# Two attention stages merged into one stream of head pairs, and an expert layer's second matmuls placed among its activations

## The diff under test

The two attentions become one loop over 16 pairs, or 32 heads (pairs 0 to 3: first attention, batch 0; 4 to 7: first attention, batch 1; 8 to 11 and 12 to 15: second attention, batches 0 and 1). The joint is done for each batch by itself, and its pieces are issued between those of other pairs: for batch 0 the output projection stands at step 5, the transpose and the projections at step 7; for batch 1 at steps 9 and 11. The second attention's output projection of batch 0 stands at step 13, that of batch 1 behind the loop. The values of the second attention share one PSUM bank. In the experts the second matmuls of a pair of experts stand among the first matmuls of later ones, the routing weights are written to DRAM and read back spread over the partitions by eight DMAs, and the bias and the sum of the experts are two accumulations in two banks. The filler matmuls between the attentions (`spare(0, 5)`) and the fill of the second attention's start (`spare(4, 5)`) are gone. The remaining edits renumber semaphore counts.

```diff
+        routed = nc.dram_tensor("routed", (NE, 2 * N), F32, kind="Internal").ap()
...
+
+            sp.wait_ge(sem("x_wTs"), 1)
+            sp.dma_start(routed, wT).then_inc(sem("x_routed"), 16)
+            sp.wait_ge(sem("x_routed"), 16)
+            for e in range(NE):
+                sp.dma_start(wide[64 * (e % 2):64 * (e % 2) + 64, e // 2], routed[e].partition_broadcast(64))\
+                    .then_inc(sem(f"x_wide{e // 4}"), 16)
...
-            attention(0, r_scores, r_values)
-            pe.wait_ge(sem("r_oT"), 2)
             wo = W1.of(w1t, "o").rearrange("p (g c) -> p g c", g=2)
-            for a in range(HALF):
...
+            def edge_out(b):
+
+                pe.wait_ge(sem("r_oT"), b + 1)
+                for a in range(HALF):
                     for g in range(2):
-                        last = pe.matmul(PS[:, 6, gr * D:(gr + 1) * D], opad[:, 2 * b + g, a * P:(a + 1) * P],
+                        last = pe.matmul(PS[:, 4 + b, a * D:(a + 1) * D], opad[:, 2 * b + g, a * P:(a + 1) * P],
                                          wo[:, g], start=(g == 0), stop=(g == 1))
-            last.then_inc(sem("r_out"), 1)
-            spare(0, 5)
-
-
-            to_T2(Y, PS[:, 7, 0:N], "ln_norm", 3, "turned")
-            pe.wait_ge(sem("turned_sb"), 3)
-            pe.wait_ge(sem("ld_w2"), 16)
-            for t, name in enumerate(("q", "k")):
-                for c in range(4):
-                    last = by_batch(lambda b: pair_of(4 * t, c)[:, b],
-                                    lambda r: W2.of(w2t, name)[r, c * P:(c + 1) * P], T2b)
-                    if c % 2:
-                        last.then_inc(sem("a_proj"), 1)
-            pe.wait_ge(sem("a_q"), 4)
-            for a in range(HALF):
-                for b in range(B):
-                    r = slice(64 * b, 64 * b + 64)
-                    pe.matmul(PS[:, a * B + b], T2b[r, a * P:(a + 1) * P], W2.of(w2t, "v")[r],
-                              start=True, stop=True).then_inc(sem("a_v"), 1)
+                last.then_inc(sem("r_out"), 1)
+
+            def wide_out(b):
+
+                pe.wait_ge(sem("a_oT"), 4 * b + 4)
+                for a in range(HALF):
+                    for c in range(4):
+                        last = pe.matmul(PS[:, 5 * (1 - b), a * D:(a + 1) * D], oT[:, c, b, a * P:(a + 1) * P],
+                                         wu[:, c], start=(c == 0), stop=(c == 3))
+                last.then_inc(sem("a_out"), 1)
+
+            def turn(b):
+
+                pe.wait_ge(sem("ln_norm"), 3 + b)
+                for a in range(HALF):
+                    last = pe.transpose(PS[:, 4 + b, N + a * P:N + (a + 1) * P], hs2[b][:, a], ident)
+                last.then_inc(sem("turned"), 1)
+
+            def project_qk(b, half):
+
+                for c in range(2):
+                    for t, name in enumerate(("q", "k")):
+                        r = slice(64 * t, 64 * t + 64)
+                        last = pe.matmul(PS[:, 2 * half + t, c * N:(c + 1) * N],
+                                         W2.of(w2t, name)[r, (2 * half + c) * P:(2 * half + c + 1) * P], T2[b][r],
+                                         start=True, stop=True)
+                last.then_inc(sem("a_proj"), 1)
+
+            def project_v(b, a):
+                r = slice(64 * a, 64 * a + 64)
+                pe.matmul(PS[:, 4 + b], T2[b][r, a * P:(a + 1) * P], W2.of(w2t, "v")[r],
+                          start=True, stop=True).then_inc(sem("a_v"), 1)
 
...
+                if c < 2:
+                    pe.wait_ge(sem("a_q"), 2 * b + c + 1)
+                    pe.wait_ge(sem("a_k"), 2 * b + c + 1)
                 for a in range(2):
...
+                if c == 0:
+                    pe.wait_ge(sem("a_vs"), 2 * b + 2)
+                if p >= 1:
+                    pe.wait_ge(sem("a_oT"), p)
                 for m in range(2):
                     for t in range(2):
                         h = 2 * c + t
-                        last = pe.matmul(PS[64 * t:64 * t + 64, 4 + p % 2, 0:N], v2[:, m, b, h * D:(h + 1) * D],
+                        last = pe.matmul(PS[64 * t:64 * t + 64, 4, (p % 2) * N:(p % 2 + 1) * N], v2[:, m, b, h * D:(h + 1) * D],
                                          probsT[:, (2 * p + t) % 4, m], start=(m == 0), stop=(m == 1))
                 return last
 
...
-            attention(B * H8, a_scores, a_values)
...
+            half = PAIRS // 2
+            scores = lambda p: r_scores(p) if p < half else a_scores(p - half)
+            values = lambda p: r_values(p) if p < half else a_values(p - half)
+            for p in range(-1, PAIRS + 1):
+                joint = {7: 0, 11: 1}.get(p)
+                if joint is not None:
+                    turn(joint)
+                elif p + 1 < PAIRS:
+                    if p >= 1:
+                        pe.wait_ge(sem("h_exp"), 4 * p)
+                    scores(p + 1)
+                    if p == 0:
+                        spare(4, 5)
+                if p in (5, 9):
+                    edge_out(p // 4 - 1)
+                if p == 13:
+                    wide_out(0)
+                for t in range(2):
+                    i = 2 * p + t
+                    if 0 <= p < PAIRS:
+                        pe.wait_ge(sem("h_norm"), 2 * i + 2)
+                        if i >= 2:
+                            pe.wait_ge(sem("h_pT"), i - 1)
+                        for a in range(2):
+                            for m in range(2):
+                                last = pe.transpose(PS[:, 6 + t, m * N + a * P:m * N + (a + 1) * P],
+                                                    probs[:, t, a, m * P:(m + 1) * P], ident)
+                        last.then_inc(sem("h_t"), 1)
+                    if t == 0 and joint is not None:
+                        pe.wait_ge(sem("ld_w2"), 16)
+                        pe.wait_ge(sem("turned_sb"), 3 + joint)
+                        pe.wait_ge(sem("h_exp"), 4 * p)
+                        project_qk(joint, 0)
+                    if t == 0 and p >= 1:
+                        pe.wait_ge(sem("h_pT"), 2 * p)
+                        values(p - 1).then_inc(sem("h_av"), 1)
+                    if t == 0 and joint is not None:
+                        project_v(joint, 0)
+                if joint is not None:
+                    pe.wait_ge(sem("h_exp"), 4 * p + 4)
...
+            w2x = W3.of(w3t, "w2").rearrange("p (e c) -> p e c", e=2 * NE)
+
+            def expert_in(e):
                 if e == 2:
                     pe.wait_ge(sem("x_b1s"), 1)
                 if e >= 4 and e % 2 == 0:
...
-            pe.wait_ge(sem("x_gelu"), 14)
-            for g in range(NG):
-                a, b = divmod(g, B)
-                last = pe.transpose(PS[0:NE, 4, b * N + a * P:b * N + (a + 1) * P], rt(64 + g * NE, NE), ident)
-            last.then_inc(sem("x_wT"), 1)
-
-            w2x = W3.of(w3t, "w2").rearrange("p (e c) -> p e c", e=2 * NE)
-            selE = CONST.of(cst, "experts", NE).rearrange("p (t n) -> p t n", t=4)
-            for pair in range(4):
-                for r in range(2):
-                    for ch in range(2):
+            def expert_out(pair):
+                for ch in range(2):
+                    for r in range(2):
                         e = (2 * pair + r) * 2 + ch
-                        pe.wait_ge(sem("x_gelu"), e + 1)
+                        pe.wait_ge(sem("x_gelu"), 4 * pair + 3 + ch)
                         last = pe.matmul(PS[64 * r:64 * r + 64, pair], w2x[:, e],
                                          hid[:, e].rearrange("p b n -> p (b n)"), start=(ch == 0), stop=(ch == 1))
                 last.then_inc(sem("x_y"), 1)
-                if pair == 0:
-                    pe.wait_ge(sem("x_wTs"), 1)
-                    pe.wait_ge(sem("x_gelu"), 2 * NE)
-                if pair >= 2:
-                    pe.wait_ge(sem("x_wide"), pair - 1)
-                pe.matmul(PS[:, 5 + pair % 2], selE[:, pair], wT, start=True, stop=True).then_inc(sem("x_wbc"), 1)
+
+            for e in range(6):
+                expert_in(e)
+            pe.wait_ge(sem("x_w"), 1)
             for g in range(NG):
                 a, b = divmod(g, B)
-                cols = slice(b * N + a * P, b * N + (a + 1) * P)
-                pe.matmul(PS[:, 7, g * D:(g + 1) * D], wT[:, cols], W3.of(w3t, "b2", NE), start=True, stop=False)
-                if g == 0:
-                    pe.wait_ge(sem("x_yw"), 7)
-                last = pe.matmul(PS[:, 7, g * D:(g + 1) * D], yT[:, 0, cols], CONST.of(cst, "fold"),
-                                 start=False, stop=True)
+                last = pe.transpose(PS[0:NE, 3, b * N + a * P:b * N + (a + 1) * P], rt(64 + g * NE, NE), ident)
+            last.then_inc(sem("x_wT"), 1)
+            for e in range(6, 8):
+                expert_in(e)
+            for pair in range(2):
+                expert_out(pair)
+                for e in range(8 + 4 * pair, 12 + 4 * pair):
+                    expert_in(e)
```

(173 more changed lines are left out.)

145 lines of the change are left out of this document (41 added, 104 removed).

## The program it belongs to

```python
# first attention: 8 heads of 8 channels, rotary embedding, softmax over 256 keys, for each batch
q, k, v = xf @ Wq.T + q_bias, xf @ Wk.T, xf @ Wv.T + v_bias
q, k = _apply_rope(q, cos, sin), _apply_rope(k, cos, sin)
attn = softmax(einsum('bhnd,bhmd->bhnm', q, k) * head_dim ** -0.5)
x = x + einsum('bhnm,bhmd->bhnd', attn, v) @ Wo.T + bo
# the joint: normalise each token, project to 8 heads of 64
t = _ln_t(x)
q, kk, v = t @ Wq, t @ Wk, t @ Wv
# second attention, 8 heads of 64 channels, for each batch
t = x + (softmax(q @ kk.T) @ v) @ Wu + bu
# experts: 8 of them, top 2 for each token, all computed densely
weights = top2(softmax(t_n @ Wr + br))            # (tokens, 8)
h = gelu(einsum('end,edh->enh', xe, W1) + b1)     # 256 hidden for each expert
y = einsum('enh,ehd->end', h, W2) + b2
t = t + (weights[:, :, None] * y).sum(experts)
# then a Mamba stack of 6 layers and another expert layer
```

## Baseline

| what | before |
|---|---|
| median of 3 runs (lowest to highest) | 437.68 us (435.84 to 438.31) |
| the profiled execution's own time | 435.98 us |
| span of the profile | 434.2 us |
| TensorE matmuls busy | 355.8 us (82%) |
| VectorE busy | 318.3 us (73%) |
| ScalarE busy | 247.0 us (57%) |
| GpSimd busy | 214.3 us (49%) |
| mean granted TensorE clock | 0.932 |
| one pair of heads, steady, first attention (chain of waits, 63.19 to 66.41 us) | 3.22 us |
| one pair of heads, steady, second attention (chain, 104.46 to 107.97 us) | 3.51 us |
| output projection of the first attention (line 420, chain) | 2.00 us |
| output projection of the second attention (line 473, chain) | 3.79 us |
| TensorE busy in the q and k projections (line 274 with w2t) | 3.7 us |
| TensorE busy in the v projections (line 439) | 1.9 us |
| copies of q by ScalarE; of k and of v by VectorE | 2.06; 2.49 and 2.48 us |

### Profiler output for the unedited kernel

How to read it: one execution, slowest core, us unless ns; L and a number is a source line. 1 busy time by engine, 2 the same in 40 slices (tenths; PEclk the granted TensorE clock), 3 DMA queues, 4 the chain that set the end, 5 groups by cost and what they waited for, 6 DMA issues and landing times.

```text
span 434.2 us, 5842 instructions
## 1 busy us (share of the span) xinstructions
PE 355.8 (82%) x1804; PEld 244.8 (56%) x1804; DVE 318.3 (73%) x541; ACT 247.0 (57%) x676; POOL 214.3 (49%) x239
## 2 busy tenths in 40 slices
PE   5859899779989989688888798887888888796674
PEld 3346655655567337456666575665656656574552
DVE  3764787388835132489998999799899997979663
ACT  2001488338825622776876768578586876764061
POOL 2840820000000001598888878879787897774000
PEclk9996999999996996989998998999899998986967
DMA  7800000000000000505145071433506145050000
GB/s 248 362 2 1 0 2 2 0 1 2 1 2 2 0 0 2 187 10 194 55 181 191 6 236 39 156 105 129 195 2 233 33 163 195 2 195 0 1 2 13
DMA packets 10689, 34.18 MB, mean 79 GB/s; under 512 B 2232, under 2 KB 2856, under 8 KB 10536
## 3 DMA queue, kind: packets, MB, share of 16 engines
q1 hardware_dynamic: 10376, 33.55, 21.9%
q10 hardware_dynamic: 288, 0.33, 0.3%
HBM read 33.49 MB, written 0.38 MB: 78 GB/s over the span
## 4 chain that ended last, share of the span: by engine, by line
PE 51%; DVE 25%; ACT 13%; issue 5%; DMA 2%; POOL 2%; DVEq 0%; SPq 0%; POOLq 0%; ACTq 0%
PE PS L601 15%; DVE big L1015 7%; ACT PS L1264 4%; PE PS L580 3%; PE PS L381 3%; DVE big L1003 3%; DVE big L1022 3%; PE PS L280 2%; PE PS L274 2%; PE PS L592 2%; PE PS L462 2%; PE PS L564 2%; ACT sg L1227 2%; PE PS L523 2%; PE PS L399 2%
## 5 line engine op out<-in xcount | busy, mean ns | idle before, releaser
L1015 DVE TENSOR_TENSOR_SCAN big<-PS,big 128x1024 f32<-128x1024 f32 x48 | 109.3, 2286 | 1.7 <-ACT PS L1264 1.6
L601 PE MATMUL PS<-big,cst 128*128 128x256 f32 x384 | 97.7, 412 | 0.0
L1264 ACT ACTIVATE PS<-dt,amat 128x255 f32<-128x255 f32 x192 | 79.7, 463 | 27.2 <-DVE dt L987 21.6
L1475 POOL TENSOR_TENSOR big<-dtu,big 128x1024 f32<-128x1024 f32 x36 | 84.2, 2356 | 7.0 <-DVE dtu L990 5.5
L601 PEld LDWEIGHTS PS<-big,cst 128*128 128x128 f32 x384 | 77.8, 208 | 15.4 <-issue 3.7
L1121 ACT ACTIVATE big<-PS 128x512 f32<-128x512 f32 (+1 forms) x44 | 25.5, 588 | 35.7 <-PE PS L531 9.5
L1022 DVE TENSOR_TENSOR big<-big,PS 128x1024 f32<-128x1024 f32 x36 | 43.9, 1218 | 0.9
L1508 POOL TENSOR_SCALAR lnv<-mv 128x4 f32<-128x4 f32 x1 | 0.4, 417 | 82.3 <-DVE mv L707 82.3
L580 PE MATMUL PS<-stack,pick_b 96*128 96x256 bf16 x144 | 23.3, 287 | 17.4 <-DVE big L1022 9.7
L1164 ACT ACTIVATE big<-PS,big 128x256 f32<-128x256 f32 x64 | 29.6, 472 | 13.7 <-DVE big L833 13.7
L1483 POOL TENSOR_TENSOR big<-big 128x1024 f32<-128x1024 f32 x12 | 28.3, 2361 | 2.8 <-DVE big L1015 2.8
(11 more groups left out here) (291 smaller groups left out, 650.9 us busy)
## 6 DMA issues: line engine op xcount, KB each, us to landing
big<-spill SPq DMA_DIRECT2D x48, 512.0 KB, 5.6
wmt<-in_wm SPq DMA_DIRECT2D x6, 418.0 KB, 3.7
w3t<-in_w SPq DMA_DIRECT2D x1, 1588.0 KB, 13.5
w2t<-in_w SPq DMA_DIRECT2D x1, 896.0 KB, 10.2
cst<-in_const SPq DMA_DIRECT2D x1, 848.0 KB, 8.0
w5t<-in_w SPq DMA_DIRECT2D x1, 812.0 KB, 15.3
w1t<-in_w SPq DMA_DIRECT2D x1, 385.0 KB, 8.5
rowt<-in_rows SPq DMA_DIRECT2D x1, 360.0 KB, 6.2
```

Of the source, the lines that this page charges most:

```text
L601: last = pe.matmul(yps, ident, hc[:, g, s], start=False, stop=(g == NSG - 1 and s == SG - 1))
L1015: v.tensor_tensor_scan(flat(hst[g][:]), flat(da[g % 2]), flat(dbu[:, g]), 0.0, ALU.mult, ALU.add).then_inc(sem("m_h"), 1)
L1264: one = act.activation(da[g % 2][:, n, 1:N], dt[b][:, 1:N], ACT.Exp, scale=amat[k][:, col:col + 1])
L1475: pool.tensor_tensor(dbu[:, g], dtu[b][:].unsqueeze(1).to_broadcast([P, SG, N]), bsp[b][:, SG * (g - 1):SG * g], ALU.mult).then_inc(sem("m ...
```

## A guess before measuring

The prediction took nearly full engines, TensorE above all, to bound the merged stream and TensorE the experts; 5 (stream) + 2 (tail) + 5 (experts) made 12 us off 437.7, so 426 us, range 421 to 432.

## On the chip

The edit saved 2.8% of the run time.

The changed kernel takes 426.37 us (median of 4 runs, 422.38 to 427.11) against 438.0 us of the kernel before on the same chip (435.84 to 440.11); the ratio is 0.9716, with a 95% interval of 0.9638 to 0.9794. It is 11.6 us faster by the medians.

A forecast was written before the change was run, and what follows sets the result against it.

The forecast's parts named there:

- 5 us in the merged attentions: Both attentions as one stream: joint and second fill hidden among other pairs, so the stream ends about 5 us earlier.
- 2 us in the tail behind them: Behind the stream: only one batch's output projection and statistics are left, 2 us less.
- 5 us in the experts: Expert layer: interleaved matmuls end the stage near 155 us; 6 us gained, taken as 5.
- the feared other way: Joints' pieces stall the stream, ending 4 us later, and the routing weights' DRAM trip delays the experts' tail: 440 us; slower 0.03.
- the stage's length: Experts: TensorE bounds the interleaved stage, which should end near 155 us with a tail of 3 us.
- 17 us of matmuls: Experts, interleaved: TensorE needs eight times 1.16 us and four times 1.87 us; GELUs set the old pace from 137.88 us.
- The allowance of 1 us for the trip of the weights through DRAM: Experts: of 6 us gained only 5 were taken, in case the weights' trip through DRAM comes late.
- a joint of 14.2 us and a second fill of about 5 us: Between the attentions and at the second one's start: serial chain and pipeline fill together hold 19 us that can be hidden.
- 11.5 us of TensorE's work: Work entering the stream: output projection 2.0 us, turns 0.9, q and k 3.7, v 2 to 4, half the second projection 1.9.
- 2 us of slack: In the stream: steady slack absorbs about 2 us of the added TensorE work; TensorE was busy 26.0 us of 30.
- 4 us of bubbles: At the two joints: the next scores wait for fresh q and k, 4 us added.
- The value projections: Projections to v at the joints, now issued half by half: 2 to 4 us of TensorE work added to the stream.

## Afterwards

### Why the prediction was right in its total and wrong in its parts

The forecast was 426 us, from 5 us in the merged attentions, 2 us in the tail behind them and 5 us in the experts. The time is 426.4 us, but the parts in the traces are about 0.8, 0.3 and 9.4 (10.6 us in all): a miss of 6 us in the attentions and the tail and one of 4 us in the experts, with opposite signs. That the total came out was luck. Nothing of the feared other way came either: the stream did not end later than before, and the trip of the routing weights through DRAM held up nothing at the end.

**The main cause of the gain is the expert layer.** Its stage, from the router's logits to the start of the next layer, fell from 29.8 to 21.5 us, and the fillers behind it, up to the next layer's first transposes, from 5.95 to 4.76 us: 9.4 us. With the experts' part of the change alone the kernel took 426.6 us against 438.1, ratio 0.976 (0.9671 to 0.9849). With the experts' part taken back and the merged attentions kept it took 433.0 us, ratio 0.9896. The stage measured 29.76 and 29.78 us in the two traces with the old experts and 21.34 to 21.71 us in five traces with the new ones.

**How the experts gained it.** That TensorE would bound the stage was right: its matmuls are busy for 20.7 of 21.5 us. Two things were joined. Four matmuls that spread the routing weights are gone; putting four of their size back lengthened the stage by 4.06 us, half of the 8.25. The other half, as the difference, is the overlap and a shorter end: second matmuls run where TensorE had waited for GELUs, and behind the last of them ScalarE's copy (0.61 us) and the bias's share of the small last matmuls are gone, so that the next layer follows after 2.4 us, where 5.0 us passed before; the last multiplication and addition on VectorE still stand there. The step that failed is the stage's length. Its 17 us of matmuls were counted from the first GELU at 137.9 us, as if none ran before; in both traces the first four of the sixteen halves run ahead of it (from 135.2 us before, 134.4 us after), which is two of the eight units of 1.16 us that were counted. The second matmuls end at 152.6 us, not at 155, and the end behind them took 2.4 us, not 3. The allowance of 1 us for the trip of the weights through DRAM was not needed either: VectorE got the first of them at 147.5 us, half a microsecond behind the second pair's product, and had caught up when the last product came at 152.6 us. The trip took 6.5 us (from 141.1 to 147.5 us): 1.5 us until the write of 16 KB let the reads start, 1.9 us more until the fourth read was issued, and 3.0 us from there to its landing (each read is 128 KB). The Trainium skill, "DMA: Bandwidth & Descriptors", section "Anatomy of one DMA — SWDGE (gpsimd) path", puts a fixed cost of about 2 us on each DMA of the GpSimd path. These DMAs are issued by SyncE and are not on that path, so the measured durations are used.

**The fillers were not forecast.** In the old experts TensorE is idle for nearly all of 159 to 161 us (busy 0.25 of 2 us), then has small matmuls, and the fillers behind run at the lower level of the clock: granted 0.51, 5.95 us. With the new experts TensorE is idle there for about half a microsecond, and the stretch took 4.76 us in two traces, where the clock fell all the same a little later, and 3.8 us in four; in those the fillers ran at full clock in 3.2 us and the next transposes waited for the layer norm. This is 1.2 to 2.1 us more. The shorter stretch was seen with both forms of the attentions; that the idle time of 2 us is what let the clock fall is not shown.

**The merged attentions gave 0.8 us, not 5.** That is 78.04 against 77.25 us, in two traces in which the granted clock stayed at 1.00 all through. The forecast had them remove a joint of 14.2 us and a second fill of about 5 us, which is right, and put back 11.5 us of TensorE's work, less 2 us of slack, plus 4 us of bubbles. The trace shows how much came back. Around the joint of batch 0, from the scores of pair 7 to those of pair 10, three steps took 16.3 us, against 9.7 at a steady 3.22: 6.7 us. Around the joint of batch 1, pair 11 to 14, they took 17.6 against 10.5 at 3.51: 7.1 us. The output projections in the stream added 0.9, 0.6 and 1.5 us to their steps. Together 16.8 us, and the last step is about 1 us longer for the residual and statistics of batch 0: some 18 of the 19 us.

The step that failed is the slack of 2 us. It was read from a window of 30 us (85 to 115 us) in which TensorE was busy for 26.0 us; but that window holds the end of the old joint, where TensorE waited 2.5 us for the copies of k and v, and the second start. The steady pairs by themselves had next to none. Two windows of the kernel before, three pairs of the first attention and three of the second (columns: PE, PEld, DVE, ACT, POOL, granted clock):

```profile
59.97:69.64 9.67, 9.67 (x74) 5.69 (x74) 8.29 (x25) 9.05 (x30) 0.00 (x0) 1.00 0.00 1
104.46:115.01 10.55, 9.96 (x73) 6.03 (x74) 8.99 (x27) 9.04 (x32) 0.00 (x0) 1.00 0.00 1
```

In the first attention TensorE is busy all the time; in the second it waits 0.2 us in a pair. The work was also more than counted: the projections to q and k took 4.2 us in four pieces, not 3.7, and those to v 4.2, which makes about 13 us in place of 11.5. What is left of the 18 us, about 5, is waits, where 4 us had been put for the bubbles. TensorE's idle time, span less busy, was 11.0 us of 78.0 before and 10.75 of 77.25 after: the waits of the old joint came back at the two new ones. What the stream shed in TensorE's time was filler (two blocks of ten passes, 2.4 us each, between the attentions and at the second start), and its place was taken by dearer projections and by waits.

The value projections were put at 2 to 4 us; they took 4.2. Before, eight passes that used the upper and lower rows of the array in turn took 1.88 us together; issued half by half, two passes take 1.12 us. The Trainium skill, "TensorE: Matmul & The Clock Gate", section "Part 3: Packing small matmuls — row/col tiling", says that matmuls in different row groups run at the same time. The trace agrees: the eight passes in turn, 0.59 us each, overlap to 1.88 us, and two passes on the same rows do not. But this work is only half on the chain: with the value projections narrowed to 64 columns the two joints were 0.7 us shorter each and the attentions 1.6 us, the second half of the saving being lost to the hand-over that follows. At a joint no next pair is in flight, so the row maxima, exponentials and divisions of the next pair stand open; in these waits more or less of TensorE's work passes unseen.

**The tail gave 0.3 us, not 2.** The forecast followed the output projection and the statistics, now of one batch alone. The projection did get shorter, from 3.79 to 2.00 us. But the 32 passes of one column for the experts' bias stand behind it in TensorE's queue, before and after the change, ahead of the transposes that wait for the layer norm; the norm was done more than 3 us before the transposes could start. These passes took 5.03 us, where they had taken 3.66 us, because the granted clock fell within them and not behind them; this took back 1.4 of the 1.8 us. The step that failed is the path: the residual and the statistics were not on it, and the block that was on it did not keep its length. How much it takes varies (4.42, 4.83 and 5.22 us in three other traces with the merged attentions, 4.68 us in one with the separate ones), so the 0.3 us holds for this pair of traces; the whole stretch was 8.5 to 9.3 us with the short projection and 9.5 and 10.6 us with the long one. With only one of the sixteen bias products kept, the stretch from the last output projection to the logits fell from 9.1 to 5.1 us.

**What stays open.** The merged attentions alone measured 5.1 us below the kernel before by the medians, ratio 0.9896 (0.9816 to 0.9976), while its stages explain 1.0 us. In one trace with the old attentions the clock was low at both starts, and they took 81.1 in place of 78.0 us. In two traces of the stream there was one such stretch, at its start in one and near its end in the other, and it cost 1.4 to 1.5 us. One start less may be worth something on average, and single runs at nearly the same mean clock suggest 1.6 to 3.2 us in all. That the stream keeps the clock up more often was not shown, nor why the clock fell where it did.

### What to carry to other kernels

Where work is moved into a pipeline whose engines hand work to one another at every step, count it in full, joints above all, and take the slack from the steady steps alone: TensorE's 87% around the host was 100% in one attention's steady pairs and 94% in the other's, and most of the rest was the very waiting that was to be removed. Before the gain of a shorter tail is counted, read the queue of the engine that runs the next step; a block of cheap instructions ahead of it can be what ends last. When a total comes out as forecast, still compare the stages: here an error of 4 us in one part was hidden by one of 6 us in the others.

### What the runs showed of the hardware

- The granted clock can fall while TensorE is busy without a gap: under sixteen products of one column (32 passes) in the changed kernel it is 1.00 up to 128 us and 0.50 from 129 us, with TensorE busy for all of each microsecond. The block took 3.66 us where the clock held to its end and 5.03 us where it did not. In all six traces with the whole block the clock was at 0.50 within it or right behind it. That the products are the cause is not shown: with one of them kept, the clock fell too, 3 us behind it, after an idle time of 1.22 us. At the lower level the last output projection took 3.68 us in place of 2.00.

```profile
127.00:128.00 1.00, 1.00 (x11) 1.00 (x11) 0.83 (x5) 0.53 (x3) 0.00 (x0) 1.00 0.00 0
128.00:129.00 1.00, 1.00 (x9) 1.00 (x8) 0.85 (x2) 0.36 (x2) 0.00 (x0) 0.72 0.00 0
129.00:130.00 1.00, 1.00 (x6) 1.00 (x6) 0.00 (x0) 0.00 (x0) 0.00 (x0) 0.50 0.00 0
```

- One idle gap did not decide the clock: TensorE waited 2.03 or 2.04 us ahead of the last pair's transposes in five traces of the merged attentions. In one of them the clock then fell to 0.50 for some 3 us, and eight passes of the values took 1.98 us; in four it stayed at 1.00, and they took 1.08 us.
- The same instructions from the first transposes of the next layer on took 260.9 to 265.3 us in eight traces. Times of single kernels spread by 3 to 8 us, with mean granted clocks of 0.91 to 0.95.
